# Attention chain spread over more steps, and scatter-additions of neighbouring blocks allowed to overlap

**Profiler page.** One profiled execution on the slowest core, in us unless ns is written; L12 is line 12 of the kernel. 1 busy time (PEld: TensorE's weight loads), 2 busy tenths in 40 slices (PEclk: granted clock), 3 DMA queues, 4 the chain that ended last, 5 costly groups with the idle time before them and its releaser, 6 DMA issues.

```text
span 1217.0 us, 18584 instructions
## 1 busy us (share of the span) xinstructions
PE 871.8 (72%) x5580; PEld 803.1 (66%) x5581; DVE 421.5 (35%) x1222; ACT 357.9 (29%) x858; POOL 453.8 (37%) x386
## 2 busy tenths in 40 slices
PE   3776777777778656459887777777777677877773
PEld 3665666666666544349876777777777677867773
DVE  4455554655555542233222222222222222222220
ACT  3555434444444210004222222222222222222221
POOL 2047654445363562203333333333333333333334
PEclk8889888888888965559888889989888988888886
DMA  3245443334433321138666666666656666656663
GB/s 130 87 136 159 164 157 114 140 106 158 148 111 118 124 93 48 52 125 253 174 178 155 166 157 175 157 160 180 181 156 165 159 161 182 166 152 160 158 156 42
DMA packets 64333, 175.27 MB, mean 144 GB/s; under 512 B 8866, under 2 KB 32420, under 8 KB 54180
## 3 DMA queue, kind: packets, MB, share of 16 engines
q1 hardware_dynamic: 30468, 128.68, 33.1%
q0 software_dynamic: 27168, 37.70, 14.7%
q10 hardware_dynamic: 6656, 8.39, 2.4%
HBM read 120.28 MB, written 54.46 MB: 144 GB/s over the span
## 4 chain that ended last, share of the span: by engine, by line
DMA 38%; issue 22%; PE 14%; POOL 13%; DVE 5%; ACT 2%; POOLq 1%; SPq 0%; DVEq 0%; ACTq 0%
DMA out<-ys,token_u 37%; POOL rows_by_expert L496 5%; PE ps_o L1036 5%; POOL weighed L462 3%; POOL qf L469 2%; POOL out L527 2%; PE ps_t L1122 2%; PE ps_o L1133 2%; PE ps_h L1036 1%; PE ps_g L1075 1%; PE ps_k L1036 1%; PE ps_q L1036 1%; PE ps_y L1036 1%; DVE xr L871 1%; DMA w1b<-w_split 0%
## 5 line engine op out<-in xcount | busy, mean ns | idle before, releaser
L527 POOL DMA_INDIRECT out<-ys,token_u x142 | 222.2, 1565 | 479.4 <-DMA out<-ys,token_u 374.4
L1036 PE MATMUL ps_h<-xgs,w1b 128*128 128x256 f32 x1704 | 271.2, 315 | 145.8 <-DVE xgs L1007 142.8
L1036 PEld LDWEIGHTS ps_h<-xgs,w1b 128*128 128x128 f32 x1704 | 242.0, 215 | 158.8 <-DVE hts L1012 146.7
L1036 PE MATMUL ps_y<-w2s,hts 128*128 x1704 | 252.3, 303 | 0.1
L1036 PEld LDWEIGHTS ps_y<-w2s,hts 128*128 128x128 f32 x1704 | 241.2, 214 | 0.3 <-issue 0.3
L676 ACT ACTIVATE ys<-ps_y,factor 128x256 f32<-128x256 f32 x142 | 59.5, 470 | 476.7 <-DMA out<-ys,token_u 474.2
L1000 DVE SCALAR_TENSOR_TENSOR factor<-block_row,done_rows,xg 128x2 f32<-128x2 f32 x71 | 15.7, 222 | 414.6 <-DMA out<-ys,token_u 413.4
L496 POOL DMA_INDIRECT rows_by_expert<-xa,slot_u x124 | 121.5, 980 | 41.6 <-issue 32.6
L1012 DVE SCALAR_TENSOR_TENSOR hts<-ps_h,hts 128x512 fp32r<-128x512 f32 x142 | 97.5, 687 | 78.5 <-ACT hts L670 78.5
L1036 PE MATMUL ps_k<-wkq,xns 128*128 128x264 f32 x384 | 75.0, 336 | 44.2 <-DVE kf L740 34.0
L1036 PEld LDWEIGHTS ps_k<-wkq,xns 128*128 128x128 f32 x384 | 60.6, 213 | 58.3 <-DVE kf L740 41.6
(11 more groups left out here) (145 smaller groups left out, 896.8 us busy)
## 6 DMA issues: line engine op xcount, KB each, us to landing
w1b<-w_split SPq DMA_DIRECT2D x71, 1024.0 KB, 6.9
xg<-rows_by_expert SPq DMA_DIRECT2D x71, 266.0 KB, 2.7
xt<-in_L_attn_x SPq DMA_DIRECT2D x16, 512.0 KB, 4.2
wraw<-in_L_ffn_W ACTq DMA_DIRECT2D x32, 256.0 KB, 2.8
w_split<-w1p SPq DMA_DIRECT2D x8, 1024.0 KB, 6.9
xr<-in_L_attn_x SPq DMA_DIRECT2D x16, 512.0 KB, 5.3
out<-xr SPq DMA_DIRECT2D x16, 512.0 KB, 2.6
out<-ys,token_u POOLq DMA_INDIRECT x142, 7.2
```

Source lines behind the costliest of these rows:

```text
L527: pool.indirect_dma_start(out_tokens, bass.IndirectOffsetOnAxis(ap=token_u[:, k, s:s + 1], axis=0), ys[:, k % 2, s], None, compute_op=ALU. ...
L1036: ins = nc.tensor.matmul(out, stationary(s_), moving(m_), start=first and i == 0, stop=last and i == len(PASSES) - 1)
```

**Old kernel.**

- time, median of 3 runs: 1223.09 us (1219.78 to 1225.12)
- profiled execution, its own time: 1218.97 us
- its span in the profile: 1217.0 us
- PE (TensorE matmul) busy: 871.8 us, 72%
- POOL (GpSimd) busy: 453.8 us, 37%
- DVE (VectorE) / ACT (ScalarE) busy: 421.5 us, 35% / 357.9 us, 29%
- chain of work that ended last: DMA: 38%, of it `out<-ys,token_u` 37%
- mean traffic: 144 GB/s

**Reference program.**

```python
xn = layernorm(x)
# attention, 16 heads of 16 channels, linear in the length
q, k = elu(xn @ Wq.T + bq) + 1, elu(xn @ Wk.T + bk) + 1
v = xn @ Wv.T + bv
kv = einsum('bthd,bthe->bhde', k, v)
denom = einsum('bthd,bhd->bth', q, k.sum(axis=1))
attn = (einsum('bthd,bhde->bthe', q, kv) / clip(denom, 1e-6)[..., None]) @ Wo.T + bo
# experts: each token goes to its best 2 of 8
probs = softmax(xn @ Wg); topw, topi = top_k(probs, 2); topw /= topw.sum()
combine = sum(one_hot(topi, 8) * topw[..., None], axis=1)
y = einsum('enf,efd->end', relu(einsum('nd,edf->enf', xn, W1)), W2)
out = x + attn + einsum('ne,end->nd', combine, y)
```

**Patch.** In the second stage there are two semaphores for the additions, for even and odd blocks, and `ys` has four buffers. A block's additions wait for those of the block two before. For those of the block just before they wait only where `apart` is 1: where the expert differs, or where the block's window of rows reaches back over rows already done. `tables()` works that out into `landed_by`.

In the first stage the chain's slots are moved, the two halves of a projection have a slot each, `ms` has two buffers, `qf` has seven, and weighing no longer waits for a projection. For the last sequence weigh and scale run on VectorE. `tables()` runs at the last unit's slots, ahead of the last chain. Relu and exp write straight into `kf` and `qf`; several buffers share memory.

```diff
-QRING = 6
+QRING = 7
-        ys = sb(f, "ys", [P, 2, SUB, C])
+        ys = sb(f, "ys", [P, STEP, SUB, C])
-        ms = sb(c, "ms", [P, 2, HALVES, C], F32R)
+        ms = sb(c, "ms", [P, 2, 2, HALVES, C], F32R)
+        landed_by = sb(ctx, "landed_by", [P, BLOCKS], I32)
...
-        SLOTS = TT + NT + 6
+        SLOTS = TT + NT + 14
+        ADDS = 16 * SUB
-        WEIGH, SCALE, TURN, PROJECT = 5, 6, 7, 8
+        WEIGH, SCALE, TURN, SPLIT, PROJECT, ADD = 7, 9, 11, 12, 13, 14
...
         def weigh(g):   # GpSimd
                 wait(pool, den_summed, g)
-                wait(pool, o_ready, 2 * g)
...
                 g = attention(at, WEIGH)
-                if g is not None:
+                if g is not None and g < GROUPS - GB:
                     weigh(g)
                 g = attention(at, SCALE)
-                if g is not None:
+                if g is not None and g < GROUPS - GB:
                     scale(g)
...
         # GpSimd, second stage
                     b = STEP * p + k
+                    if isinstance(b, int) and b <= 2:
+                        wait(pool, added[(b + 1) % 2], ADDS * min(b, 1))
+                    else:
+                        landed = pool.value_load(landed_by[0:1, bass.ds(b, 1)], min_val=ADDS, max_val=ADDS * BLOCKS)
+                        pool.wait_ge(added[(k + 1) % 2], landed)
+                    wait(pool, added[k % 2], ADDS * (2 * p + k // 2))
                     pool.wait_ge(y_scaled, SUB * (b + 1))
                     pool.wait_ge(token_ready, b + 1)
-                    wait(pool, added, 16 * SUB * b)
                     pool.sem_inc(pool_passed, 1)
                     for s in range(SUB):
                         pool.indirect_dma_start(out_tokens, bass.IndirectOffsetOnAxis(ap=token_u[:, k, s:s + 1], axis=0),
-                                                ys[:, k % 2, s], None, compute_op=ALU.add).then_inc(added, 16)
+                                                ys[:, k, s], None, compute_op=ALU.add).then_inc(added[k % 2], 16)
...
         # ScalarE, scale_y
-                wait(act, added, 16 * SUB * (b - 1))
-                nc.scalar.activation(ys[:, k % 2, s], ps_y[:, k % 2, s], ACT.Copy, scale=factor[:, k, s:s + 1]).then_inc(y_scaled, 1)
+                wait(act, added[k % 2], ADDS * (2 * p + k // 2 - 1))
+                nc.scalar.activation(ys[:, k, s], ps_y[:, k % 2, s], ACT.Copy, scale=factor[:, k, s:s + 1]).then_inc(y_scaled, 1)
...
         # VectorE, tables()
-                a_ended(dve)
+                dve.wait_ge(zq_ready, TT)
...
+                then(nc_v.tensor_tensor(apart[:, 1:BLOCKS], expert_f[:, 1:BLOCKS], expert_f[:, 0:BLOCKS - 1], ALU.not_equal))
...
+                done = then(nc_v.scalar_tensor_tensor(out=apart[:, 1:BLOCKS], in0=done_rows[:, 1:BLOCKS], scalar=1.0,
+                                                      in1=apart[:, 1:BLOCKS], op0=ALU.is_ge, op1=ALU.max))
+                dve.wait_ge(t_step, done)
+                nc_v.scalar_tensor_tensor(out=landed_by[:, 1:BLOCKS], in0=apart[:, 1:BLOCKS], scalar=float(ADDS),
+                                          in1=landed_base[:, :], op0=ALU.mult, op1=ALU.add).then_inc(table_ready, 1)
...
                 if w is not None and u == 3:
                     slots(w)
+                    if w == UNITS - 1:
+                        tables()
...
+                g = attention(at, WEIGH)
+                if g is not None and g >= GROUPS - GB:
+                    weigh(g)
+                g = attention(at, SCALE)
+                if g is not None and g >= GROUPS - GB:
+                    scale(g)
-            tables()
-            dve.wait_ge(table_ready, 3)
+            dve.wait_ge(table_ready, 4)
             attention_ended(dve)
...
         # TensorE
                 g = attention(at, PROJECT)
                 if g is not None:
-                    output_projection(g)
+                    output_projection(g, 0)
+                g = attention(at, PROJECT + 1)
+                if g is not None:
+                    output_projection(g, 1)
```

More of the change, by code:

```diff
@@ L119, in block_kernel @@
         block_iota = sb(c, "block_iota", [P, BLOCKS])
-        shared = ExitStack()
-        weighed = sb(shared, "weighed", [P, TILES, C])
-        shared.close()
+        weighed = sb(c, "weighed", [P, TILES, C])
         qs = sb(c, "qs", [P, 2, HALVES, GT], F32R)
+        table = ExitStack()
+        pairs_f = sb(table, "pairs_f", [P, E])
+        pairs_i = sb(table, "pairs_i", [P, E], I32)
+        blocks_i = sb(table, "blocks_i", [P, E], I32)
+        blocks_f = sb(table, "blocks_f", [P, E])
+        blocks_of_before = sb(table, "blocks_of_before", [P, E, E])
+        start_block = sb(table, "start_block", [P, E])
+        steps_of = sb(table, "steps_of", [P, 2, E])
+        apart = sb(table, "apart", [P, BLOCKS])
+        begun = sb(table, "begun", [P, BLOCKS, E])
+        begun_at = sb(table, "begun_at", [P, 2, BLOCKS, E])
+        expert_f = sb(table, "expert_f", [P, BLOCKS])
+        at_f = sb(table, "at_f", [P, 2, BLOCKS])
+        wanted = sb(table, "wanted", [P, BLOCKS])
+        window = sb(table, "window", [P, BLOCKS])
+        last_window = sb(table, "last_window", [P, BLOCKS])
+        row_f = sb(table, "row_f", [P, BLOCKS])
+        table.close()
         a = ExitStack()
+        xns = sb(a, "xns", [P, 2, 2, HALVES, GT], F32R)
         wkq = sb(a, "wkq", [P, 2, HALVES, KG + C], F32R)
-        over_c = sb(a, "over_c", [P, P])
         minus_half = sb(a, "minus_half", [P, TILES])
@@ L311, in attention_ended, with chunk, query_row @@
             eng.wait_ge(base_moved, UNITS)
+        def chunk(c):
+            return c // 4, (0, HALVES, 1, HALVES + 1)[c % 4]
         def chunk_parts(c):
-            e, kind = c // 4, c % 4
+            e, kind = chunk(c)
             if kind < HALVES:
-                return [w1p[:, kind, i] for i in (HI, LO)]
+                return [w1p[:, i] for i in (HI, LO)]
             first = (kind - HALVES) * FC // 2
             return [w2s[:, i, e, first:first + FC // 2].rearrange("p a n -> p (a n)") for i in (HI, LO)]
+        def query_row(i):
+            return qf[:, i // TILES % QRING, i % TILES]
         def unit_rows(w):
@@ L362, in _ @@
                     load_x(at // TILES + 3)
-                if at < TT and at % 8 == 4:
-                    store_w1(at // 8)
-                g = attention(at, PROJECT - 4)
+                if at < TT and at % 4 == 2:
+                    store_w1(at // 8, at % 8 // 4)
+                g = attention(at, ADD - 5)
                 if g is not None:
                     load_xr(g)
-                g = attention(at, PROJECT + 1)
+                g = attention(at, ADD + 1)
                 if g is not None:
@@ L372, in _ @@
             a_ended(sp)
-            sp.wait_ge(table_ready, 3)
+            sp.wait_ge(table_ready, 4)
             def load_w1(b, k):
@@ L394, in _ @@
             blocks(sp, step)
-            sp.wait_ge(added, 16 * SUB * BLOCKS)
+            for k, s in enumerate(added):
+                sp.wait_ge(s, ADDS * ((BLOCKS - k + 1) // 2))
         @block.gpsimd
@@ L502, in _ @@
                 g = attention(at, WEIGH)
-                if g is not None:
+                if g is not None and g < GROUPS - GB:
                     weigh(g)
                 g = attention(at, SCALE)
-                if g is not None:
+                if g is not None and g < GROUPS - GB:
                     scale(g)
                 w, u = unit(at)
[L509 to L513, removed]
+                if w is not None and u == 1:
+                    name_tokens(w)
+                if w is not None and u >= 3:
+                    send(w, u - 3, 6)
+                elif 0 <= at // UT - 2 < UNITS and u == 0:
+                    send(at // UT - 2, 5, 6)
             for k, s in enumerate(out_stored):
                 pool.wait_ge(s, 16 * GROUPS // 2)
-            pool.wait_ge(table_ready, 3)
+            pool.wait_ge(table_ready, 4)
             def step(p, count, last):
@@ L542, in leading_ffn @@
                 act.wait_ge(ffn_raw[c % 2], 16 * (c // 2 + 1))
-                if c % 4 < HALVES:
-                    wait(act, w1_stored, 16 * (c // 4))
+                e, kind = chunk(c)
+                if kind < HALVES:
+                    wait(act, w1_stored, 16 * (HALVES * e + kind))
                 nc.scalar.copy(chunk_parts(c)[HI], wraw[:, c % 2]).then_inc(ffn_hi, 1)
@@ L566, in key @@
                 act.wait_ge(zk_ready, i + 1)
-                wait(act, k_ready, i)
-                nc.scalar.activation(kneg[:, :], ps_k[:, 0:C], ACT.Relu, scale=-1.0).then_inc(kneg_ready, 1)
+                wait(act, kx_used, i - TILES + 1)
+                nc.scalar.activation(kf[:, i % TILES], ps_k[:, 0:C], ACT.Relu, scale=-1.0).then_inc(kneg_ready, 1)
             def key_exp(i):
                 act.wait_ge(kneg_ready, i + 1)
-                nc.scalar.activation(kneg[:, :], kneg[:, :], ACT.Exp, scale=-1.0).then_inc(kexp_ready, 1)
```

(109 more changed lines are left out.)

107 lines of the change are left out of this document (42 added, 65 removed).

**After the run.** The edit saved 23.9% of the run time.

The changed kernel takes 930.67 us (median of 4 runs, 927.3 to 932.09) beside 1221.66 us for the kernel before on the same chip: a ratio of 0.7612, 95% interval 0.7582 to 0.7642. The profiled execution's span is 930.3 us beside 1217.0 us. The prediction was 1008 us, with 960 us as the lower end of its range.

A forecast was written before the change was run, and what follows sets the result against it. Output additions were taken to bind the second stage. From 1223 us, 174 us came off there and 37 us for the first stage, last chain, tables and loads: 1012 us, lowered to 1008, range 960 to 1075 us.

The forecast's parts named there:

- The bound of the second stage: Second stage: additions to the output, not TensorE, bind; two 1.57 us issues and a 7.2 us landing, 9.5 us a block.
- The pace after it: Second stage: with neighbours of one expert overlapping, DMA sets 6.2 us a block, 6.8 us with weight loads landing later.
- The 20 us allowed for the end: Very end of the second stage: waits that four buffers cannot absorb there, allowed 20 us on top of 71 x 6.8.
- Four buffers to absorb the blocks that still wait: Second stage: perhaps 20 of 71 blocks still wait; four buffers absorb most of that, except at the very end.
- Looser turnarounds may give back 10 us in all: First stage: 16 tiles take 112 us with TensorE busy for 84; looser turnarounds may save 10 us in all.
- Behind the last tile: Last sequence's chain: 19 us a group becomes 13, some 25 us over four groups, less about 10 for work pushed back.
- tables and loads: Before the second stage: tables and first loads, 16 us with TensorE nearly idle, mostly vanish under the chain, saving 12 us.
- The strongest rival: Second stage: overlapping additions crowd DMA, a block takes 10 us, longer slot schedule gives nothing; 1255 us. Chance of slower 0.02.

**Why the prediction was wrong.**

**What sets the outcome.** The kernel went from 1221.66 to 930.67 us chiefly because a block's output additions no longer wait for those of the neighbouring block to land. With this overlap alone, on the kernel before, it took 1017.61 us beside 1217.57 us, 200 us less; with the overlap alone taken out of the changed kernel it took 1138.38 us. The second cause is the place of the expert-weight splitting in the first stage: 46 us when moved alone in the kernel before, 25 to 29 us when moved back in the changed kernel. With both halves of a projection in one slot again the changed kernel took 950.27 us, so their separate slots are worth about 20 us. The other changes of the first stage (the remaining slots, writing relu and exp in place, weigh and scale on VectorE, the earlier tables) were not run apart.

**The bound of the second stage: right.** The prediction said that each block (9.5 us) was set by two issues of 1.57 us and a landing of 7.2 us, not by TensorE. With additions serial again, the stage took 688.1 us; with them overlapped it takes 470.3 us.

**The pace after it: right mechanism, one term too large.** The prediction took 6.8 us a block: 6.2 us that a block's 1.56 MB need at 250 GB/s, and 0.6 us for loads of first-layer weights that crowded DMA would delay. A stretch of the trace before had shown 6.0 us. In the changed kernel 3102 matmuls between 500 and 880 us, at 52 a block, are 59.7 blocks in 380 us, or 6.4 us. DMA engines are 91 to 94% busy there at 245 to 251 GB/s, and TensorE 96 to 98% busy. So TensorE's own work is 6.2 us of the 6.4 us. It waits for the DMA of first-layer weights only 12 times in the stage, 11.1 us in all, which is 0.2 us a block. The 0.4 us too much in the pace are 28 us over 71 blocks. These are the waits of the changed kernel from 460 us on:

```profile
ACT ys L693 <- PE ps_y L1079: 52.3, 57, 2.4
...
ACT ys L693 <- DMA out<-ys,token_u: 12.7, 14, 0.9
...
PE ps_h L1079 <- DMA w1b<-w_split: 11.1, 12, 3.0
```

The 20 us allowed for the end was near: the last matmul starts at 912.5 us and the span ends at 930.3 us, 18 us later. GpSimd's last three blocks go out 6.5 us apart, each waiting for the one ahead:

```profile
910.17 1.56 POOL L542 DMA_INDIRECT out<-ys,token_u  x1 [3.03 <-DMA out<-ys,token_u]
912.03 1.56 POOL L542 DMA_INDIRECT out<-ys,token_u  x1 [0.30 <-issue]
...
916.64 1.56 POOL L542 DMA_INDIRECT out<-ys,token_u  x1 [3.05 <-DMA out<-ys,token_u]
918.50 1.56 POOL L542 DMA_INDIRECT out<-ys,token_u  x1 [0.30 <-issue]
923.16 1.56 POOL L542 DMA_INDIRECT out<-ys,token_u  x1 [3.10 <-DMA out<-ys,token_u]
925.02 1.56 POOL L542 DMA_INDIRECT out<-ys,token_u  x1 [0.30 <-issue]
```

The forecast also said that perhaps 20 of 71 blocks would still wait. In the trace, GpSimd waits 21 times for a landing, and 47 of the 70 blocks behind the first are issued before all additions of the block ahead have landed; in the kernel before none is. 503 us was forecast for the stage and 470.3 us came, 33 us less.

**Four buffers to absorb the blocks that still wait: right that the waits are absorbed, wrong on what absorbs them.** With two `ys` buffers instead of four the stage took 474.7 us, only 4 us more.

**The projection loop of the first stage: the step that failed.** "Looser turnarounds may give back 10 us in all" was put down without a chain behind it; the loop gave 63.2 us. I had read the attention chain's changes and passed over a reordering of a few lines, which the diff as printed above leaves out and the account of the change does not name. To split an expert weight into its high and low part, ScalarE copies it and VectorE then subtracts the copy, once in two tiles. In the kernel before the copy came last in ScalarE's tile, behind the query's exp, and the subtraction stood ahead of the key's last step on VectorE in the same tile. TensorE waits for that step before it starts the next tile's keys. In the changed kernel the copy comes ahead of the key's relu, and the subtraction one tile later. The trace of the kernel before shows the cost in the first 16 tiles, where no attention chain runs:

```profile
80.60 0.60 ACT L545 CAST w2s<-wraw 128x512 fp32r<-128x512 f32 x1
...
81.23 0.69 DVE L734 TENSOR_TENSOR w2s<-wraw,w2s 128x512 fp32r<-128x512 f32 x1 [3.54 <-ACT w2s L545]
...
82.98 0.42 DVE L740 SCALAR_TENSOR_TENSOR kf<-ps_k,kneg 128x256 f32<-128x256 f32 x1
...
83.46 1.69 PE L1036 MATMUL ps_k<-wkq,xns 128*128 128x264 f32 x6 [3.46 <-DVE kf L740]
```

TensorE idles 3.46 us, and then runs six matmuls in 1.69 us that otherwise take 1.0 us. In the changed kernel the copy is 3 us old when the subtraction comes, and VectorE does not wait for it:

```profile
69.40 0.62 ACT L561 CAST w2s<-wraw 128x512 fp32r<-128x512 f32 x1
...
73.08 0.67 DVE L751 TENSOR_TENSOR w2s<-wraw,w2s 128x512 fp32r<-128x512 f32 x1
...
73.67 0.42 DVE L756 SCALAR_TENSOR_TENSOR kf<-ps_k,kf 128x256 f32<-128x256 f32 x1
...
74.19 0.97 PE L1079 MATMUL ps_k<-wkq,xns 128*128 128x264 f32 x6
```

Moved alone in the kernel before, the splitting took the kernel from 1216.0 to 1169.7 us and the first 16 tiles from 74.6 to 52.0 us. Moved back in the changed kernel it cost 25 to 29 us, and the first 16 tiles took 76.0 us. In the 48 later tiles it and the chain's new slots share one gain of 40 us (the 63.2 us less the 22.9 us of the first 16): there the splitting gave 32.2 us when moved alone, and moving it back in the changed kernel cost only 7.6 us by its profile.

With both halves of a group's projection in one slot again the kernel took 950.3 us, 20 us more than with a slot each. The prediction had not priced that wait of TensorE for VectorE's addition either, though it stood at 23.2 us between 116 and 409 us in the trace before, next to one of 27.6 us for the scaled queries:

```profile
PE ps_t L1122 <- POOL qf L469: 27.6, 10, 3.2
...
PE ps_o L1133 <- DVE xr L871: 23.2, 10, 3.1
```

Neither stands in the same list of the changed kernel between 90 and 347 us. Other waits of TensorE grew there: for VectorE's last step of the key they are 25.7 us instead of 9.7 us, and for that of the query 19.3 us instead of 2.6 us.

**Behind the last tile: right on the chain, wrong on tables and loads.** The prediction put 27 us on this part (25 from a shorter chain, 12 from tables and loads out of the way, less 10 for work pushed back); 17.8 us came. The last groups go at 12 us each instead of 19, where 13 had been forecast. From the projection of the last sequence's sums by `wos` to the last output projection the time fell from 77.6 to 57.7 us, 20 us. The tables do run earlier, but TensorE still stands idle 6.6 us for the first listed rows and 3.0 us for the first weights, so that the stretch up to the second stage's first matmul fell only from 15.4 to 10.6 us, 5 us instead of 12. Ahead of `wos` the part grew: seven groups' projections now lie behind the last tile instead of six (196 matmuls into `ps_o` against 168), and the tables, 7 us of VectorE, stand ahead of the step that starts the last sequence's chain; no run took the two apart. Up to the projection by `wos` this part is longer than before, 44.5 us against 37.6, where 10 us had been allowed; from there on it is 68.3 us against 93.0.

```profile
409.40:447.00 37.60, 22.91 (x114) 17.98 (x115) 18.26 (x61) 3.67 (x8) 20.65 (x18) 0.82 0.27 100
447.00:540.00 93.00, 43.96 (x153) 33.76 (x153) 26.54 (x54) 5.85 (x10) 22.20 (x15) 0.50 0.17 64
...
347.20:391.70 44.50, 24.33 (x117) 19.38 (x116) 29.27 (x89) 4.50 (x10) 26.27 (x23) 0.73 0.31 104
391.70:460.00 68.30, 44.40 (x180) 35.48 (x179) 30.97 (x44) 5.66 (x10) 3.25 (x3) 0.65 0.30 103
```

**The sum.** 33 us in the second stage and 53 us in the projection loop were left out, 9 us behind the last tile was promised in vain: 33 + 53 - 9 = 77 us. The forecast's own sum of 1012 us less 77 us is 935 us, beside the 930.67 us measured; the 4 us between them are mostly that the sum set out from 1223 us, while the profiled execution from which these parts are read took 1218.97 us. That the forecast then said 1008 us instead of 1012 us had no term behind it. The lower end of 960 us left no room for the loop.

The strongest rival, that crowded DMA would stretch a block to 10 us, did not come: with the DMA engines 88% busy a block took 6.4 us, and its second addition landed a median 7.0 us after its issue, as against 6.9 us before.

**The clock.** The granted clock has two levels, 1.2 GHz (0.50) and 2.4 GHz (1.00), and a stretch's figure is its mean. In the second stage it rose from 0.87 to 0.98 when TensorE no longer paused in each block, which is 72 of the stage's 207 us. The forecast had this inside its pace, as it took it from a stretch at 1.00. The Trainium skill, "TensorE: Matmul & The Clock Gate", section "What's actually happening", says of it: "the default state is throttled, and activity releases the throttle". The rows above agree: behind the idle 3.46 us the clock stood at 0.50, and six matmuls took 1.69 us instead of 1.0 us. But not every such wait was followed by the lower level: with the splitting moved back in the changed kernel, six matmuls behind idle times of 2.98 and 2.85 us took 0.99 and 1.00 us at a clock of 1.00, and six behind 2.86 us took 1.45 us at 0.61.

**What to carry to other kernels.**

Where one DMA's landing gates the next one's issue, ask which pairs can touch the same bytes and wait only for those; here that took a block from 9.5 us to 6.4 us, and two buffers were nearly enough. In a loop over several engines, look on each engine for a side job that waits for another engine and stands ahead of the step that the slowest engine needs; moving it one tile later gave 46 us for a few lines in the kernel before. Time each part of a program apart and read every reordered line of a diff against a timeline of one iteration, before giving "the rest" a round number.

**What the runs showed of the hardware.**

Small instructions of VectorE that read two tensors from SBUF were held until GpSimd's large tensor instruction beside them had ended. The changed kernel's timeline, around 348 and 355 us:

```profile
347.85 2.35 POOL L471 TENSOR_TENSOR weighed<-qf,ksum 128x1024 f32<-128x1024 f32 x1
...
348.46 1.77 DVE L773 TENSOR_TENSOR gdiff<-gtop 128x8 f32<-128x8 f32 x1
...
354.67 5.10 DVE L788 TENSOR_TENSOR chosen<-expert_iota,gidx_f 128x64 bf16<-128x64 f32 x2
...
355.18 1.95 POOL L478 TENSOR_TENSOR qf<-qf,inv 128x1024 f32<-128x1024 f32 x1
357.05 0.21 POOL L484 COPY xa<-token_id 128x8 f32<-128x8 f32 x1
357.20 2.34 POOL L471 TENSOR_TENSOR weighed<-qf,ksum 128x1024 f32<-128x1024 f32 x1
```

The first has a median of 0.17 us and took 1.77 us, ending less than 0.05 us after GpSimd's; one of the second pair has a median of 0.22 us and took 4.97 us, over two GpSimd instructions. The Trainium skill, "GPSIMD Engine Reference", section "Specifications", says that GpSimd's SBUF interfaces are shared with VectorE, with contention for VectorE instructions that have two SBUF inputs. These rows agree with it. So do those that were not held beside such an instruction: VectorE's key step, which reads one of its two inputs from PSUM, took 0.41 us as elsewhere. But a one-input instruction (`gden<-gexp`) was held too, 0.82 us instead of 0.15 us in the kernel before. No run here took GpSimd's instructions away to measure what the holds cost in the end.

The output additions did not land sooner when they overlapped, though the page's median says so (5.7 us instead of 7.2 us). Both additions of a block count on one semaphore, and half of its count may be made up of steps of either addition; only the full count says that both have landed. Taken apart, the first of each pair went from 7.3 to 5.2 us and the second from 6.9 to 7.0 us. From a block's first issue until both had landed it took a median 8.7 us in the kernel before and 8.9 us in the changed one, with the DMA engines 63% and 88% busy. So the gain of the overlap is that blocks no longer stand in line, and not that one of them got faster.
